# Output product of an attention block in three f16 terms, with z split on VectorE and W_O on GpSimd

## Chip, cores, metric
The kernel runs on one core of a Trainium2 chip. The metric is the device time of one execution in microseconds, the median over the runs. The engines are TensorE (PE), VectorE (DVE), ScalarE (ACT), GpSimd (POOL) and SyncE (SP), which issues most DMAs.

## What is computed
One transformer layer over x of shape (2, 1024, 128), all in f32:

```python
xn = layernorm(x)
q, k, v = einsum(W_Q, xn), einsum(W_K, xn), einsum(W_V, xn)     # 16 heads of 64
attn = softmax(where(causal, k @ q / 8), axis=-1)
z = attn @ v
s = einsum('aeh,bach->bce', W_O, z)                             # the output product
logits = xn @ gate_w + gate_b                                   # 64 experts, top 3, 64 slots each
h = gelu(slots @ w1 + b1); y = h @ w2 + b2
f = sum over the 3 experts of gate * y
out = x + s * silu(f)
```

## The kernel before
**Tiling.** Heads go in pairs (8 of them), so that two heads of 64 fill 128 partitions. A pair has 32 items: batch b (2), row tile i (8 tiles of 128 rows), head h (2). The main loop of each engine, `body(p, kind)`, runs over the 32 steps of a pair; kinds are first (pair 0), second (1), mid (2 to 6), last (7) and end (what pair 7 leaves over).

**A step s.** TensorE computes the scores of item s into PSUM (`scores`, L671 to L674: two f16 products and the mask), then transposes the probabilities of item s - 2 (`transposes`, L688), then does the "small uses" that a table puts in this step (`misc_use`, from L692). VectorE takes the row minimum of the scores (`minima`, L1154), copies the first four transposed blocks to SBUF (L1170, for tiles 4 to 7) and consumes small uses (`consume`, from L1180). ScalarE does the exponential (L866), copies the other blocks (L887), and consumes its part. Each engine works strictly in the order written. Scores of step s need the exponential of step s - 2, as there are two PSUM tiles for scores.

**The small uses** are named by tuples: `("q", b, i)`, `("k", b, i)`, `("v", b, i)` project half i of batch b (for batch 0 already of the next pair); `("rsum", b, g)` transposes the reciprocal sums of rows; `("pv", b, g)` multiplies probabilities and V for four row tiles (g = 0: 16 matmuls of L743, g = 1: 32); `("out", b, g)` is the output product (L752); `("toks"/"tok", e)`, `("up", e)`, `("down", e)` transpose the tokens of a unit of two experts and do its two layers. Batch 1, g = 1 of a pair is left to the next one, steps 1 to 4. The tables FIRST, SECOND, MIDDLE and FINAL, say in which step and order they come. Uses are numbered through, and use n goes to PSUM bank n % 2, `ps_m`: it waits until use n - 2 has been consumed (`misc_done`).

**What is made of z.** "pv" leaves z of 4 x 128 rows, unnormalised, in PSUM. VectorE multiplies it by the reciprocal sums into `z_sb` (L1201). "out" then does four f32 matmuls of 128 columns with `z_sb` as weights and `w_o` moving (L752; each f32 matmul shows as two passes in the profile), and VectorE adds the bank to `s_acc` (L1211).

**W_O.** SyncE loads `w_o` of pair p (`load_wo`, L392) once "out" (1, 1), the last reader of the pair before, has been issued on TensorE.

**GpSimd** scatters the tokens to their expert slots by 48 indirect DMAs (L567), then splits w1 of each of 32 units into a high and a low f16 part (cast L583, subtraction L584), unit u when "up" of unit u - 2 is done; it also makes the low half of the Q, K, V weights of six of the pairs (L573). At the end it gathers expert results by 48 indirect DMAs (L593); sums over them are on VectorE (L1125).

**The end.** SyncE stacks the halves of q and k of a batch by 12 DMAs (`stack`, L401) when all four q and k uses of it are consumed; scores of step 16 wait for them.

## Time and profile before

| | before |
|---|---|
| median of 3 runs | 660.57 us (659.89 to 661.01) |
| profiled execution | 662.64 us, its span from the first to the last instruction 660.5 us |
| granted TensorE clock, mean | 0.98 |
| busy: TensorE, its weight loads | 607.5 us, 409.1 us |
| busy: VectorE, ScalarE, GpSimd | 432.6, 429.3, 207.1 us |
| a middle pair | 75.5 us |

Busy time of TensorE counts the whole latency of a matmul, and matmuls overlap; what one costs in a row of them is the distance from start to start. "Idle before" is the time an engine stood still before an instruction, and what ended it. Granted clock is 1.00 at 2.4 GHz and 0.50 at 1.2 GHz.

### The profile page before, as it was taken

How to read it: one execution, taken by the hardware profiler on the slowest of the kernel's cores; microseconds unless marked ns; L12 is line 12 of the kernel's file. 1: busy time of each engine (PE TensorE's matmuls, PEld its weight loads, DVE VectorE, ACT ScalarE, POOL GpSimd, SP SyncE). 2: the span in 40 equal slices, each digit the busy share in tenths (PEclk: the TensorE clock that was granted, in tenths of full speed). 3: DMA queues.
4: the chain of work that ended last, by engine and by line, in shares of the span. 5: the costliest groups of instructions: out<-in, count | busy, mean ns of one | idle time of the engine just before them, and what ended most of it. 6: DMA issues, size and time to landing. Idle time of an engine off the chain costs nothing.

```text
span 660.5 us, 13631 instructions
## 1 busy us (share of the span) xinstructions
PE 607.5 (92%) x5400; PEld 409.1 (62%) x5400; DVE 432.6 (65%) x805; ACT 429.3 (65%) x1041; POOL 207.1 (31%) x183
## 2 busy tenths in 40 slices
PE   3678999899999999999999999999999999997884
PEld 1546565565767666676766757676766757665452
DVE  7589665665847666675847757575856758464577
ACT  3365756666587748865687757866687756776563
POOL 1100777826120313013130413012130331137772
PEclk9779999999999999999999999999999999998998
DMA  3704823042702646056521647056430556217223
GB/s 91 228 0 97 312 67 80 18 104 73 212 11 65 186 156 179 5 132 236 131 92 32 168 177 209 6 118 247 100 125 12 131 228 169 81 45 207 53 52 85
DMA packets 44848, 77.97 MB, mean 118 GB/s; under 512 B 7464, under 2 KB 22204, under 8 KB 44784
## 3 DMA queue, kind: packets, MB, share of 16 engines
q1 hardware_dynamic: 41712, 72.57, 37.4%
q0 software_dynamic: 3072, 4.52, 2.6%
q8 instruction: 43, 0.70, 0.4%
q14 instruction: 21, 0.17, 0.1%
HBM read 45.29 MB, written 8.39 MB: 81 GB/s over the span
## 4 chain that ended last, share of the span: by engine, by line
PE 64%; DVE 16%; ACT 12%; SPq 3%; issue 3%; DMA 2%; DVEq 0%
PE ps_m L743 17%; PE ps_t L688 13%; PE ps_s L671 6%; ACT probs L866 6%; PE ps_s L672 6%; DVE row_min L1154 5%; PE ps_m L619 4%; PE ps_m L752 4%; PE ps_m L783 3%; SPq L401 3%; ACT probsT L887 3%; PE ps_m L772 3%; DVE parts L1022 2%; PE ps_m L623 2%; PE ps_m L720 2%
## 5 line engine op out<-in xcount | busy, mean ns | idle before, releaser
L866 ACT ACTIVATE probs<-ps_s,row_min 128x128 f32<-128x128 f32 (+7 forms) x256 | 190.4, 744 | 205.0 <-DVE row_min L1154 204.3
L1154 DVE TENSOR_REDUCE row_min<-ps_s 128x1 f32<-128x128 f32 (+7 forms) x256 | 189.9, 751 | 42.6 <-PE ps_s L674 40.1
L688 PE MATMUL ps_t<-ident,probs 128*128 128x128 f32 x1152 | 182.3, 280 | 13.5 <-ACT probsT L887 7.9
L688 PEld LDWEIGHTS ps_t<-ident,probs 128*128 128x128 f32 x1152 | 124.5, 142 | 41.8 <-ACT probsT L887 18.0
L671 PE MATMUL ps_s<-q_hl,k_hh 128*128 128x512 f16 (+3 forms) x384 | 126.7, 330 | 14.2 <-ACT probs L866 8.2
L743 PE MATMUL ps_m<-probsT,v_sb 128*64 128x512 f32 (+3 forms) x768 | 130.9, 490 | 1.0 <-issue 1.0
L672 PE MATMUL ps_s<-q_hl,k_ll 128*128 128x512 f16 (+3 forms) x384 | 120.9, 328 | 0.0
L583 POOL CAST w_hl<-w_sb 128x1024 f16<-128x1024 f32 x32 | 33.2, 1038 | 276.2 <-PE ps_m L772 183.9
L887 ACT ACTIVATE probsT<-ps_t 128x128 f32<-128x128 f32 (+3 forms) x256 | 111.3, 435 | 2.5 <-PE ps_t L688 2.2
L743 PEld LDWEIGHTS ps_m<-probsT,v_sb 128*64 128x64 f32 x768 | 52.7, 137 | 78.4 <-issue 71.0
L1170 DVE COPY probsT<-ps_t 128x512 f32<-128x512 f32 x128 | 87.2, 682 | 6.2 <-PE ps_t L688 5.6
L1022 DVE SCALAR_TENSOR_TENSOR parts<-ps_m,parts 128x512 f16<-128x512 f32 x64 | 42.3, 687 | 57.2 <-ACT parts L827 57.2
L584 POOL TENSOR_TENSOR w_hl<-w_sb,w_hl 128x1024 f16<-128x1024 f32 x32 | 68.3, 2136 | 2.6
L567 POOL DMA_INDIRECT slots_dram<-xn,to_slot x48 | 47.5, 989 | 62.4 <-DVE to_slot L1108 48.1
L671 PEld LDWEIGHTS ps_s<-q_hl,k_hh 128*128 128x128 f16 x384 | 38.6, 101 | 45.4 <-ACT probs L866 12.6
L1201 DVE TENSOR_TENSOR z_sb<-ps_m,rec_rows 128x512 f32<-128x512 f32 x32 | 22.1, 691 | 62.8 <-PE ps_m L743 55.1
L674 PE MATMUL ps_s<-mask,ident_b 128*128 128x128 bf16 x256 | 56.7, 222 | 0.0
L619 PE MATMUL ps_m<-xT_hl,w_hl 128*128 128x512 f16 x192 | 51.3, 395 | 1.7 <-DVE parts L1022 1.0
L866 ACT ACTIVATION_READ_ACCUMULATOR probs<-ps_s,row_min 128x1 f32 x256 | 51.2, 200 | 0.0
L672 PEld LDWEIGHTS ps_s<-q_hl,k_ll 128*128 128x128 f16 x384 | 37.9, 99 | 20.3 <-issue 0.3
L593 POOL DMA_INDIRECT w_sb<-results_dram,from_slot x36 | 36.4, 1011 | 33.1 <-DMA results_dram<-y_sb 22.5
L827 ACT ACTIVATE parts<-ps_m 128x512 f16<-128x512 f32 x64 | 36.8, 603 | 3.9 <-PE ps_m L619 3.8
(95 smaller groups left out, 616.3 us busy)
## 6 DMA issues: line engine op xcount, KB each, us to landing
w_sb<-w2b_in SPq DMA_DIRECT2D x32, 576.0 KB, 7.4
w_sb<-w1b_in SPq DMA_DIRECT2D x32, 516.0 KB, 4.3
q_hl<-parts SPq DMA_DIRECT2D x64, 128.0 KB
k_hh<-parts SPq DMA_DIRECT2D x64, 128.0 KB
k_ll<-parts SPq DMA_DIRECT2D x64, 128.0 KB
slots_dram<-w_sb SPq DMA_DIRECT2D x4, 512.0 KB, 4.1
tok<-slots_dram SPq DMA_DIRECT2D x32, 64.0 KB, 2.2
results_dram<-y_sb SPq DMA_DIRECT2D x32, 64.0 KB, 4.9
```

Of the source, the lines that this page charges most:

```text
L584: pool.tensor_tensor(w1_hl[:, e % 2, 1, :], w1_sb[:, e % 3, 0:2 * HID], w1_hl[:, e % 2, 0, :], ALU.subtract).then_inc(w1_split, 1)
L619: last = pe.matmul(ps_m[bank][:, :], w, x[:, at:at + W4], start=(m == 0), stop=(m == 2))
L671: pe.matmul(o, k_hh[b][:, h, rows], q_hl[b][:, h, cols], start=True, stop=False)
L672: last = pe.matmul(o, k_ll[b][:, h, rows], q_hl[b][:, h, cols], start=False, stop=not has_diagonal)
L674: last = pe.matmul(ps_s[t % 2][:, P * i:n], ident_b[:, :], mask[:, :], start=False, stop=True)
L688: last = pe.transpose(ps_t[n % 2][:, P * (j % GRP):P * (j % GRP) + P], probs[:, t % SLOTS, P * j:P * j + P], ident[:, :])
L743: last = pe.matmul(o[DH * h:DH * h + DH, off:W4], v_sb[b][:, j, DH * h:DH * h + DH], probsT[g][:, h, j, off:W4], start=(j == 0), stop=(j = ...
L866: act.activation(probs[:, t % SLOTS, 0:n], ps_s[t % 2][:, 0:n], ACT.Exp, bias=row_min[:, t % 4:t % 4 + 1], scale=-1.0, accum_out=row_sum[: ...
L887: act.activation(probsT[g][:, h, GRP * g:i + 1, P * (i % GRP):P * (i % GRP) + P], ps_t[n % 2][:, 0:P * m].rearrange("p (a b) -> p a b", b= ...
L1022: dve.scalar_tensor_tensor(out=parts[:, q + 1, cols], in0=ps_m[bank][:, :], scalar=(1.0 if what == "q" else SCALE), in1=parts[:, q, cols], ...
L1154: dve.tensor_reduce(row_min[:, t % 4:t % 4 + 1], ps_s[t % 2][:, 0:P * (i + 1)], AX_X, ALU.min).then_inc(min_ready, 1)
L1170: dve.tensor_copy(probsT[1][:, h, 0:GRP, P * (i % GRP):P * (i % GRP) + P], ps_t[n % 2][:, :].rearrange("p (a b) -> p a b", b=P)).then_inc( ...
```

## The change
Z is split into a high and a low f16 part. VectorE does three operations where it did one: the multiplication into `z_sb` (f32, now one buffer), a copy to f16 (`z_hl[:, g, 0]`) and the subtraction of that from `z_sb` (`z_hl[:, g, 1]`); each waits for the one before (`link`), and only the last frees the bank. GpSimd splits W_O in the same way, once per pair (`split_wo`): pair 0 ahead of the scatter, pairs 1 to 6 ahead of the work on unit 2 of each five, pair 7 after the last unit. "out" waits for `wo_split` in place of `wo_in`, and its four f32 matmuls become twelve f16 ones (high z x high W, high z x low W, low z x high W). The tables SECOND, MIDDLE and FINAL are new; FIRST stays.

```diff
@@ -91,13 +91,13 @@
 
 
 MIDDLE = {
-    1: [("rsum", 1, 1), ("toks", 0)], 3: [("pv", 1, 1)], 4: [("out", 1, 1)], 5: [("q", 1, 0), ("q", 1, 1)],
-    7: [("down", 0), ("v", 1, 0)], 9: [("down", 1)], 11: [("k", 1, 0), ("k", 1, 1)], 12: [("down", 2), ("down", 3)],
-    13: [("v", 1, 1)], 14: [("up", 0), ("rsum", 0, 0)], 15: [("tok", 2), ("pv", 0, 0)], 16: [("out", 0, 0)],
-    17: [("rsum", 0, 1)], 19: [("up", 1), ("tok", 3)], 21: [("down", 4), ("q", 0, 0), ("q", 0, 1)],
-    23: [("k", 0, 0), ("pv", 0, 1)], 24: [("up", 2)], 25: [("out", 0, 1), ("rsum", 1, 0)], 26: [("k", 0, 1)],
-    27: [("pv", 1, 0), ("tok", 4)], 28: [("up", 3)], 29: [("v", 0, 0)], 30: [("up", 4)],
-    31: [("out", 1, 0), ("v", 0, 1)],
+    1: [("rsum", 1, 1)], 2: [("toks", 0)], 3: [("pv", 1, 1), ("v", 1, 0)], 4: [("out", 1, 1)],
+    5: [("q", 1, 0), ("q", 1, 1)], 7: [("down", 0)], 9: [("down", 1)], 11: [("k", 1, 0), ("k", 1, 1)],
+    12: [("down", 2), ("down", 3)], 13: [("rsum", 0, 0), ("v", 1, 1)], 14: [("up", 0)],
+    15: [("tok", 2), ("pv", 0, 0)], 16: [("out", 0, 0)], 17: [("rsum", 0, 1)], 19: [("up", 1), ("tok", 3)],
+    21: [("q", 0, 0), ("q", 0, 1)], 23: [("k", 0, 0), ("pv", 0, 1)], 24: [("up", 2), ("down", 4)],
+    25: [("out", 0, 1), ("rsum", 1, 0)], 26: [("tok", 4), ("k", 0, 1)], 27: [("pv", 1, 0)],
+    28: [("v", 0, 0), ("up", 3)], 30: [("up", 4)], 31: [("out", 1, 0), ("v", 0, 1)],
 }
 
 FIRST = {
@@ -109,21 +109,20 @@
 }
 
 SECOND = {
-    1: [("rsum", 1, 1)], 2: [("q", 1, 0)], 4: [("q", 1, 1), ("pv", 1, 1)], 8: [("out", 1, 1)], 10: [("k", 1, 0)],
-    11: [("k", 1, 1), ("v", 1, 0)], 12: [("rsum", 0, 0)], 15: [("pv", 0, 0)], 16: [("v", 1, 1)], 17: [("toks", 0)],
-    18: [("out", 0, 0), ("rsum", 0, 1)], 19: [("up", 0), ("tok", 2)], 20: [("up", 1)],
-    21: [("q", 0, 0), ("q", 0, 1)], 23: [("k", 0, 0), ("pv", 0, 1)], 25: [("up", 2)], 26: [("tok", 3), ("k", 0, 1)],
-    27: [("rsum", 1, 0), ("out", 0, 1)], 28: [("up", 3)], 29: [("tok", 4), ("v", 0, 0)],
-    30: [("up", 4), ("pv", 1, 0)], 31: [("v", 0, 1), ("out", 1, 0)],
+    1: [("rsum", 1, 1)], 2: [("q", 1, 0)], 4: [("q", 1, 1), ("pv", 1, 1)], 6: [("out", 1, 1)], 10: [("k", 1, 0)],
+    11: [("k", 1, 1), ("v", 1, 0)], 12: [("rsum", 0, 0), ("v", 1, 1)], 13: [("pv", 0, 0)],
+    17: [("toks", 0), ("rsum", 0, 1)], 19: [("up", 0), ("tok", 2)], 20: [("up", 1)], 21: [("q", 0, 0), ("q", 0, 1)],
+    23: [("pv", 0, 1), ("k", 0, 0)], 24: [("up", 2), ("out", 0, 0)], 26: [("tok", 3), ("k", 0, 1)],
+    27: [("rsum", 1, 0)], 28: [("tok", 4), ("pv", 1, 0), ("v", 0, 0)], 29: [("up", 3)],
+    30: [("up", 4), ("v", 0, 1)], 31: [("out", 1, 0), ("out", 0, 1)],
 }
 
 FINAL = {
-    1: [("toks", 5), ("rsum", 1, 1)], 3: [("pv", 1, 1), ("down", 0)], 4: [("q", 1, 0), ("down", 1)],
-    6: [("up", 5), ("down", 2), ("q", 1, 1)], 7: [("down", 3)],
-    8: [("up", 6), ("down", 4), ("out", 1, 1), ("down", 5)], 9: [("down", 6)], 11: [("k", 1, 0)], 12: [("k", 1, 1)],
-    13: [("v", 1, 0), ("rsum", 0, 0)], 15: [("pv", 0, 0)], 16: [("v", 1, 1)], 19: [("rsum", 0, 1)],
-    22: [("out", 0, 0)], 23: [("pv", 0, 1)], 26: [("out", 0, 1)], 27: [("rsum", 1, 0)], 28: [("pv", 1, 0)],
-    31: [("out", 1, 0)],
+    1: [("rsum", 1, 1), ("toks", 5)], 3: [("pv", 1, 1)], 4: [("down", 0), ("out", 1, 1), ("q", 1, 0), ("down", 1)],
+    5: [("q", 1, 1)], 6: [("up", 5)], 7: [("down", 2), ("down", 3), ("up", 6), ("down", 4)],
+    8: [("down", 5), ("down", 6)], 9: [("k", 1, 0), ("rsum", 0, 0)], 11: [("v", 1, 0), ("k", 1, 1)],
+    12: [("pv", 0, 0)], 13: [("v", 1, 1)], 23: [("out", 0, 0)], 24: [("rsum", 0, 1)], 25: [("pv", 0, 1)],
+    26: [("out", 0, 1), ("rsum", 1, 0)], 28: [("pv", 1, 0)], 31: [("out", 1, 0)],
 }
 
 
@@ -208,6 +207,7 @@
         w_qkv = sb("w_qkv", [P, 3, P])
         w_hl = sb("w_hl", [P, 2, 3, P], F16)
         w_o = sb("w_o", [P, D])
+        w_o_hl = sb("w_o_hl", [P, 2, D], F16)
 
         parts = sb("parts", [P, 4, S], F16)
         q_hl = [sb(f"q_hl{b}", [P, 2, S], F16) for b in range(B)]
@@ -222,7 +222,8 @@
         rec_wide = sb("rec_wide", [P, 2, 2 * GRP, DH])
         probsT = [sb(f"probsT{g}", [P, 2, GRP * (g + 1), W4]) for g in range(2)]
         rec_rows = sb("rec_rows", [P, 2, W4])
-        z_sb = sb("z_sb", [P, 2, W4])
+        z_sb = sb("z_sb", [P, W4])
+        z_hl = sb("z_hl", [P, 2, 2, W4], F16)
 
         tok = sb("tok", [P, 3, D])
         w1_sb = sb("w1_sb", [P, 3, W1_ROW])
@@ -295,6 +296,8 @@
         w_high = sem("w_high")
         w_split = sem("w_split")
         wo_in = sem("wo_in")
+        wo_high = sem("wo_high")
+        wo_split = sem("wo_split")
         stacked = [sem(f"stacked{b}") for b in range(B)]
         hi_ready = sem("hi_ready")
         scores_ready = sem("scores_ready")
@@ -559,6 +562,13 @@
             pool.wait_ge(xn_ready, TILES)
             pool.memset(s_acc[:, :, :], 0.0).then_inc(acc_zero, 1)
 
+            def split_wo(pair):
+                pool.wait_ge(wo_in, 16 * (pair + 1))
+                pool.tensor_copy(w_o_hl[:, 0, :], w_o[:, :]).then_inc(wo_high, 1)
+                pool.wait_ge(wo_high, pair + 1)
+                pool.tensor_tensor(w_o_hl[:, 1, :], w_o[:, :], w_o_hl[:, 0, :], ALU.subtract).then_inc(wo_split, 1)
+
+            split_wo(0)
             pool.wait_ge(zero_filled, 64)
             pool.wait_ge(routed, 1)
             for t in range(TILES):
@@ -574,6 +584,8 @@
 
             for u in range(E // 2):
                 e = unit_slot(u)
+                if e == 2:
+                    split_wo(1 + u // MID_FFN)
                 if u == 2 or u > MID_FFN and e == 3 and u // MID_FFN < LAST - 1:
                     low_weights(2 + u // MID_FFN)
                 pool.wait_ge(w1_in[e], 16 * (u // MID_FFN + 1))
@@ -584,6 +596,7 @@
                 pool.tensor_tensor(w1_hl[:, e % 2, 1, :], w1_sb[:, e % 3, 0:2 * HID], w1_hl[:, e % 2, 0, :],
                                    ALU.subtract).then_inc(w1_split, 1)
 
+            split_wo(LAST)
             for e in range(MID_FFN):
                 pool.wait_ge(y_stored[e], 16 * (PAIRS - 2 + (e < LAST_FFN)))
             for q in range(QUARTERS):
@@ -746,11 +759,12 @@
                     if what == "out":
                         _, b, g = use
                         wait_misc_done(pe, p, kind, ("pv", b, g))
-                        if fresh(pe, wo_in, 16 * p if b and g else 16 * (p + 1)):
-                            pe.wait_ge(wo_in, 16 * p if b and g else 16 * (p + 1))
+                        if fresh(pe, wo_split, p if b and g else p + 1):
+                            pe.wait_ge(wo_split, p if b and g else p + 1)
                         for i in range(GRP):
-                            last = pe.matmul(o[:, P * i:P * i + P], z_sb[:, g, P * i:P * i + P], w_o[:, :],
-                                             start=True, stop=True)
+                            for m, (z, w) in enumerate(((0, 0), (0, 1), (1, 0))):
+                                last = pe.matmul(o[:, P * i:P * i + P], z_hl[:, g, z, P * i:P * i + P],
+                                                 w_o_hl[:, w, :], start=(m == 0), stop=(m == 2))
                         return last
                     e = use[1]
                     e, own = e % MID_FFN, e
@@ -1198,7 +1212,9 @@
                         _, b, g = use
                         wait_misc_done(dve, p, kind, ("rsum", b, g))
                         wait_misc_ready(dve, p, kind, use)
-                        dve.tensor_tensor(z_sb[:, g, :], ps_m[bank][:, :], rec_rows[:, g, :], ALU.mult).then_inc(
+                        link(dve.tensor_tensor(z_sb[:, :], ps_m[bank][:, :], rec_rows[:, g, :], ALU.mult))
+                        link(dve.tensor_copy(z_hl[:, g, 0, :], z_sb[:, :]))
+                        dve.tensor_tensor(z_hl[:, g, 1, :], z_sb[:, :], z_hl[:, g, 0, :], ALU.subtract).then_inc(
                             misc_done[bank], 1)
                     elif what == "out":
                         _, b, g = use

```

## Rows read from the trace of the kernel before
**Rows 1.** The page, part 1: busy time of each engine.
```profile
PE 607.5 (92%) x5400; PEld 409.1 (62%) x5400; DVE 432.6 (65%) x805; ACT 429.3 (65%) x1041; POOL 207.1 (31%) x183
```

**Rows 2.** Windows: length, busy PE, PEld, DVE, ACT, POOL, PE clock, DMA share, GB/s.
```profile
304.86:380.33 75.47, 74.42 (x696) 50.97 (x697) 49.02 (x83) 52.58 (x129) 16.69 (x11) 1.00 0.45 131
...
603.40:607.00 3.60, 3.60 (x28) 3.53 (x29) 1.11 (x4) 1.92 (x5) 2.69 (x4) 0.54 0.59 154
```

**Rows 3.** Forms of lines, whole span: busy us, mean ns, idle before.
```profile
L1170 DVE COPY probsT<-ps_t 128x512 f32<-128x512 f32 x128 | 87.2, 682 | 6.2 <-PE ps_t L688 5.6
...
L584 POOL TENSOR_TENSOR w_hl<-w_sb,w_hl 128x1024 f16<-128x1024 f32 x32 | 68.3, 2136 | 2.6
...
L752 PE MATMUL ps_m<-w_o,z_sb 128*128 128x128 f32 x256 | 34.3, 277 | 2.2 <-DVE z_sb L1201 2.2
...
L1233 DVE TENSOR_TENSOR y_sb<-ps_m,w_sb 128x128 f32<-128x128 f32 x32 | 8.7, 285 | 7.0 <-PE ps_m L783 6.9
```

**Rows 4.** Timeline of TensorE, pair 2: start us, us, engine, line, operation.
```profile
210.35 0.83 PE L623 MATMUL ps_m<-w_hl,xT_hl 128*128 128x128 f16 x12
211.02 0.38 PE L671 MATMUL ps_s<-q_hl,k_hh 128*128 128x512 f16 x1
...
219.25 1.06 PE L752 MATMUL ps_m<-w_o,z_sb 128*128 128x128 f32 x8
220.15 0.22 PE L671 MATMUL ps_s<-q_hl,k_hh 128*128 128x128 f16 x1
```

**Rows 5.** Timeline of VectorE near the end: two linked operations.
```profile
648.18 0.68 DVE L1140 TENSOR_TENSOR xn<-xn,s_acc 128x512 f32<-128x512 f32 x1
648.90 0.69 DVE L1144 TENSOR_TENSOR xn<-xn,parts 128x512 f32<-128x512 f32 x1
```

**Rows 6.** Timeline of TensorE, pair 4, steps 4 and 8.
```profile
340.83 0.34 PE L671 MATMUL ps_s<-q_hl,k_hh 128*128 128x384 f16 x1
...
341.85 1.13 PE L752 MATMUL ps_m<-w_o,z_sb 128*128 128x128 f32 x8 [0.24 <-DVE z_sb L1201]
...
348.43 0.39 PE L671 MATMUL ps_s<-q_hl,k_hh 128*128 128x512 f16 x1
```

**Rows 7.** Timeline of VectorE, pair 4, steps 3 to 7.
```profile
341.01 0.69 DVE L1201 TENSOR_TENSOR z_sb<-ps_m,rec_rows 128x512 f32<-128x512 f32 x1 [4.75 <-PE ps_m L743]
...
343.02 0.69 DVE L1211 TENSOR_TENSOR s_acc<-ps_m,s_acc 128x512 f32<-128x512 f32 x1 [0.85 <-PE ps_m L752]
...
346.88 1.28 DVE L1154 TENSOR_REDUCE row_min<-ps_s 128x1 f32<-128x512 f32 x2
```

**Rows 8.** Timeline of VectorE, pair 2, step 15.
```profile
218.38 0.69 DVE L1201 TENSOR_TENSOR z_sb<-ps_m,rec_rows 128x512 f32<-128x512 f32 x1
```

**Rows 9.** Timeline of TensorE, pair 3, first instruction of step 25.
```profile
312.29 0.38 PE L671 MATMUL ps_s<-q_hl,k_hh 128*128 128x512 f16 x1
```

**Rows 10.** Timeline of VectorE, pair 3, steps 23 to 28.
```profile
310.72 0.69 DVE L1201 TENSOR_TENSOR z_sb<-ps_m,rec_rows 128x512 f32<-128x512 f32 x1 [2.69 <-PE ps_m L743]
...
320.57 0.69 DVE L1201 TENSOR_TENSOR z_sb<-ps_m,rec_rows 128x512 f32<-128x512 f32 x1
...
321.56 1.09 DVE L1154 TENSOR_REDUCE row_min<-ps_s 128x1 f32<-128x896 f32 x1
```

**Rows 11.** Waits, whole span: us in total, times, longest.
```profile
PE ps_t L688 <- ACT probsT L887: 7.9, 19, 1.0
...
PE ps_m L752 <- DVE z_sb L1201: 2.2, 6, 0.9
```

**Rows 12.** Timeline of TensorE, last pair, step 16.
```profile
603.38 0.23 PE L671 MATMUL ps_s<-q_hl,k_hh 128*128 128x128 f16 x1 [2.69 <-DMA k_ll<-parts]
```

**Rows 13.** Timeline of GpSimd: first and last of 48 gathers.
```profile
587.08 1.06 POOL L593 DMA_INDIRECT w_sb<-results_dram,from_slot  x1 [22.47 <-DMA results_dram<-y_sb]
...
648.45 1.28 POOL L593 DMA_INDIRECT w_sb<-results_dram,from_slot  x1 [0.30 <-issue]
```

**Rows 14.** Timeline of VectorE: the last weighted sum.
```profile
654.49 1.13 DVE L1125 SCALAR_TENSOR_TENSOR xn<-w_sb,gate,xn 128x128 f32<-128x128 f32 x4
```

## Prediction, on record before the change was built

> **What bounds the kernel now.** I read the page's engine shares first: TensorE is busy 92% of the span, VectorE and ScalarE 65% each, GpSimd 31% [rows 1]. Then the windows: one middle pair lasts 75.47 us with TensorE busy for 74.42 of them at the full granted clock (1.00, which is the 2.4 GHz level) [rows 2]. Five such pairs follow each other, so whatever shortens or lengthens one counts five times. Work removed from TensorE there pays only if no wait takes its place. The forms of line 752 give the work that the change attacks: 256 passes (eight in each of 32 uses) [rows 3]. The timeline of TensorE gives what a use costs in the queue. Starts, not durations, are to be compared, since matmuls overlap: from the first pass of an output use (219.25) to the next instruction (220.15) are 0.90 us; from the first pass of a V projection, which is twelve f16 passes of 128 columns with weights loaded as the new output product has them (210.35), to the next (211.02) are 0.67 us [rows 4].
>
> Last I read the order of events around the four head outputs of a pair, because "out" waits for z and z is made on VectorE.
>
> **TensorE's part.** Eight passes become twelve f16 ones: 0.90 - 0.67 = 0.23, and I take 0.22 us saved in each use, as other uses show 0.89. 32 x 0.22 = 7.1 us if all of it lay on the path.
>
> **GpSimd's part.** Splitting W_O is one cast and one subtraction of 128x128. The subtraction of 128x1024 takes 2.14 us [rows 3], so both together cost between 0.3 and 0.6 us, eight times. GpSimd idles for most of a middle pair (16.69 of 75.47 us busy [rows 2]). The new wait on W_O stands ahead of the weight split of unit 2, whose own release comes only with the first "up" at step 14; W_O is loaded after "out" of step 4 and is needed at step 16. Behind that wait stand only that unit's split and the Q, K, V low half. Cost nothing; if that cover were gone, 0.6 us per pair.
>
> **VectorE's part.** Where z was one operation (0.69 us from PSUM), it is now three in a chain, each linked to the one before. Two linked operations of this shape start 0.72 us apart, where the first lasts 0.68, so a link costs 0.04 [rows 5]. The subtraction is like those: 0.69. The copy f32 to f16 within SBUF isn't in the trace: at least 0.29, what the same engine takes for a quarter of the columns, at most 0.68, as the copy of this size out of PSUM [rows 3]. I take 0.45, a little under the middle. Added latency: 0.04 + 0.45 + 0.04 + 0.69 = 1.22 us (bounds 1.06 and 1.45). This is five times what TensorE saves, and it delays two things: the "out" that waits for z, and every row minimum queued behind it on VectorE.
>
> The Trainium skill (VectorE: DVE Perf Modes, "The perf-mode tier table") says that an f32 copy within SBUF runs at twice the rate of a subtraction. By its formula for fixed cost, an estimate is (256 + 151) / 0.96 = 424 ns; no row here shows it. The sum would fall by 0.03 per place.
>
> **The middle pair, place by place.**
> (A) pv(1,1) at step 3, out(1,1) at step 4. TensorE leaves pv at 340.83; z runs from 341.01 and out starts at 341.85, already late by about 0.4 us since TensorE had 0.6 us of work between [rows 6, 7]. Afterwards z is ready 1.22 later. V(1,0) (0.67 us), placed between, doesn't help what follows: VectorE adds out into the sum (343.02) before the minimum of the next tile, ScalarE's exponential and its Q halves follow that, then the minima at 346.88, and scores of step 8 (348.43) wait for the exponential made from these [rows 6, 7]. The whole chain moves by 1.22 - 0.22 (shorter out) = 1.0; I take +0.9 us, as small gaps give a little back. Bounds: +0.7 with the fast copy, +1.2 with the slow one.
> (D) pv(0,0) at step 15, out(0,0) at step 16: neither moves. z runs 218.38 to 219.07 and out starts at 219.25, without a stall to speak of [rows 4, 8]. Afterwards out starts 1.22 later: 1.22 - 0.22 = +1.0 us, and behind it TensorE has no idle time until the next long pv in which it could be made good. Bounds +0.8 and +1.2.
> (B) pv(0,1) at step 23, out(0,1) at step 25. In between stands "up 2", and now also "down 4" (moved from step 21, the same work). Uses alternate between two PSUM banks, and down 4 comes two uses after pv(0,1), so it waits for the end of the z chain: z starts at 310.72 [rows 10] and will be ready at 310.72 + 0.69 + 1.22 + 0.15 (from z's end to the start of out at A) = 312.8, while TensorE is through "up 2" at 312.29 [rows 9]. Stall 0.5, less 0.22: +0.3.
> (C) pv(1,0) at step 27, out(1,0) at step 31: out isn't late, but this is where tiles are widest and VectorE is fullest; the minimum of 896 columns follows z directly (320.57, 321.56) [rows 10], and TensorE's transposes wait here for ScalarE's copies behind the exponentials [rows 11]. V(0,0) and token 4, placed a step earlier, cover part. Between -0.2 (all covered) and +0.8 (the chain's 1.22 less a token's 0.23 and the out); nearer the covered end, +0.1.
> Sum of a middle pair: 0.9 + 1.0 + 0.3 + 0.1 = +2.3 us, five pairs +11.5 us.
>
> **First and second pair.** The first keeps its order; three outs save 0.7 us. VectorE is the busier engine there. pv(1,0) and its out stand one step apart (28, 29), which gives a stall of some 0.6, and pv(0,0) falls where TensorE already waits for VectorE, up to 1.2. Net +1.0. In the second, out(0,0) and out(0,1) move far behind their pv: 0.9 saved, about as much lost behind pv(1,1) and pv(0,0). Net 0.
>
> **Last pair and end.** K(1,1) moves from step 12 to 11 and V(1,1) from 16 to 13. TensorE now idles 2.69 us at 603.38 for the stacked K halves [rows 12], and its granted clock is 0.54 in the 3.6 us after (mostly the 1.2 GHz level, after that idle stretch), where the middle pair has 1.00 [rows 2]. K's transfers start 1.5 us earlier, V(1,1) fills 0.67, and with a short wait the slow stretch may vanish (about 1.3): 3.5 us at best. But the results are gathered by 48 indirect DMAs of GpSimd, 1.3 us apart, from 587.08 to 649.7 [rows 13]; the last weighted sum (654.49) [rows 14] cannot come much before 652, and their start moves only by the one step by which down 6 comes earlier (1 us). At the very end the z chain lies bare on VectorE's path: +1.2. Net -2.5 us, between -4 and +1.
>
> **Sum.** 11.5 + 1.0 + 0 - 2.5 = +10.0 us. The profiled execution has a span of 660.5 us and took 662.64 (2.1 us lie around the span); the median of the three runs shown is 660.57, 0.3% under it. I add to the median: 670.6 us.
>
> **The rivals.**
> *The saving stands* (25%). If the uses placed anew hide the longer z, all 7.1 us come, and the last pair's 2.5 with them: 651 us; with half the stalls hidden, 658. For it: every pair has uses between pv and out, and TensorE stood idle for z only in six places, 2.2 us in all [rows 11]. Against: in D nothing was moved, and A is bound by a chain, not by TensorE's load.
> *The orders balance* (7%): middle pairs unchanged within 0.2 us, 660 us.
> *A port shared with GpSimd* (12%), on the slow side. Mechanism: copy and subtraction read and write SBUF alone, while GpSimd issues indirect DMAs 1.00 us long every 1.30 us [rows 13], through pair 0 and most of pair 1 and in the last pair. If either operation waits for such a one, 8 chains with 1 us each come on top: 678 us. It decides once a chain meets GpSimd's work; in the middle pairs they don't meet, GpSimd's splits end before z. The Trainium skill (SBUF — State Buffer, "Who interferes with whom") states just this lock, for two-input operations and fast copies. No row of before shows an operation made longer in this way.
> *The f16 passes aren't cheaper* (1%), being bound by loading weights: the V projection speaks against it [rows 4]; 677 us.
> *As summed* (55%): 665 to 675.
>
> **Numbers.** Slower by over 0.2% (1.3 us, about what a measurement of this kernel can tell from no change): 0.55 + 0.12 + 0.01 = 0.68. Same 0.07. Faster 0.25. The likeliest case's own range is 665 to 675. The range for 8 in 10 must take in part of the faster case and the slow copy (five pairs with some 0.7 more: 674): 656 to 676.
>
> **What would show it.** Middle pairs of 77 to 78 us; a wait of line 752 (now three terms) for z in each of them of over 0.5 us at A and over 1 us at D; twelve f16 passes in 0.67 us; z chain of 1.8 to 2.0 us; no longer idle time on GpSimd that someone waits for; the wait at the stacked K halves of the last pair under 1.5 us. It would be wrong if middle pairs stay at 75.5 or fall, which would say that TensorE's stalls at A and D are given back before the next long pv, or that the chain on VectorE is much shorter.

## The result and the profile after

The changed kernel takes 685.07 us (median of 4 runs, 684.37 to 685.33), the kernel before 660.79 beside it. The ratio is 1.035, 95% interval 1.033 to 1.038: slower by 24 us, where the forecast was 10 us slower, in a range that ended at 676. The profiled execution took 684.37 us with a span of 682.6, against 660.5 before: 22.1 us more in the two traces, which I account for below.

The page of the changed kernel, part 1, answers to [rows 1]:

```profile
PE 603.4 (88%) x5528; PEld 397.7 (58%) x5528; DVE 467.1 (68%) x869; ACT 430.2 (63%) x1041; POOL 213.2 (31%) x199
```

TensorE is busy for 4.1 us less and yet the span is longer, so its idle time grew by 26 us. VectorE has 34.5 us more, in 64 more instructions. The view of windows shows one middle pair (pair 3, from the first pass of pv(1,1) to that of the next):

```profile
266.07:345.32 79.25, 74.38 (x710) 49.79 (x710) 53.50 (x90) 52.73 (x129) 16.90 (x14) 1.00 0.43 124
```

79.25 us against 75.47 in [rows 2], TensorE busy for the same 74.4 at the same clock of 1.00: each middle pair has 3.8 us of new idle time. The forms show the price of each added operation (columns as in [rows 3]):

```profile
L766 PE MATMUL ps_m<-w_o_hl,z_hl 128*128 128x128 f16 x384 | 26.4, 219 | 12.8 <-DVE z_hl L1217 8.1 <-issue 4.7
...
L1217 DVE TENSOR_TENSOR z_hl<-z_sb,z_hl 128x512 f16<-128x512 f32 x32 | 22.2, 694 | 1.1
L1215 DVE TENSOR_TENSOR z_sb<-ps_m,rec_rows 128x512 f32<-128x512 f32 x32 | 22.1, 691 | 40.3 <-PE ps_m L756 40.1
...
L1216 DVE CAST z_hl<-z_sb 128x512 f16<-128x512 f32 x32 | 14.2, 443 | 1.1
...
L569 POOL TENSOR_TENSOR w_o_hl<-w_o,w_o_hl 128x128 f16<-128x128 f32 x8 | 3.4, 429 | 0.6
L567 POOL CAST w_o_hl<-w_o 128x128 f16<-128x128 f32 x8 | 2.3, 292 | 52.7 <-DMA w_o<-wo_in 52.7
```

The copy takes 0.44 us on average (0.43 in all but two of 32), the subtraction 0.69, as forecast. The "issue" behind line 766 is the same wait for z in place D, as the timeline below shows. The waits of TensorE (us in total, times, longest) answer to [rows 11]. Out waits for z in 10 places with 8.1 us, but the scores (line 684) now wait 13.6 us for exponentials against 8.2 before (last row, of the kernel before), the transposes (line 701) wait 30 times for ScalarE's copies against 19, and the wait of line 632 is new:

```profile
PE ps_s L684 <- ACT probs L880: 13.6, 16, 3.1
...
PE ps_t L701 <- ACT probsT L901: 9.8, 30, 1.2
PE ps_t L701 <- DVE probsT L1184: 8.4, 12, 1.5
PE ps_m L766 <- DVE z_hl L1217: 8.1, 10, 2.1
...
PE ps_m L632 <- POOL w_hl L583: 5.3, 6, 1.0
```

```profile
PE ps_s L671 <- ACT probs L866: 8.2, 10, 2.7
```

In the kernel before, TensorE had not waited for GpSimd's low half of the Q, K, V weights. From here on a middle pair is read in four segments, from one long pv to the next; they are the starts of pv(1,1), (0,0), (0,1), (1,0) and the next (1,1) in the timeline of TensorE. Of the changed kernel, pair 3 (start, duration):

```profile
266.07 0.65 PE L756 MATMUL ps_m<-probsT,v_sb 128*64 128x512 f32 x2
...
298.68 0.65 PE L756 MATMUL ps_m<-probsT,v_sb 128*64 128x512 f32 x2
...
313.01 0.65 PE L756 MATMUL ps_m<-probsT,v_sb 128*64 128x512 f32 x2
...
327.69 0.65 PE L756 MATMUL ps_m<-probsT,v_sb 128*64 128x512 f32 x2
...
345.32 0.65 PE L756 MATMUL ps_m<-probsT,v_sb 128*64 128x512 f32 x2
```

Of the kernel before, the same pair:

```profile
259.63 0.65 PE L743 MATMUL ps_m<-probsT,v_sb 128*64 128x512 f32 x2
...
291.33 0.65 PE L743 MATMUL ps_m<-probsT,v_sb 128*64 128x512 f32 x2
...
304.79 0.65 PE L743 MATMUL ps_m<-probsT,v_sb 128*64 128x512 f32 x2
...
318.07 0.65 PE L743 MATMUL ps_m<-probsT,v_sb 128*64 128x512 f32 x2
...
335.09 0.65 PE L743 MATMUL ps_m<-probsT,v_sb 128*64 128x512 f32 x2
```

Segment A (pv(1,1) to pv(0,0)) lasts 32.61 us here, D 14.33, B 14.68 and C 17.63; before it was 31.70, 13.46, 13.28 and 17.02. They bear the names of the forecast's places, as the z chain of each falls in it. The same starts in every kernel that ran give this table (us; a segment is that of a usual middle pair and can differ by 0.02 from one to the next; "pair" is the mean of the five middle ones, whose lengths differ by under 0.2 us in every kernel but e6o):

| kernel | A | D | B | C | pair | median run |
|---|---|---|---|---|---|---|
| before | 31.71 | 13.46 | 13.28 | 17.01 | 75.48 | 660.8 |
| after | 32.62 | 14.33 | 14.68 | 17.63 | 79.26 | 685.1 |
| e1: split, old order | 32.60 | 14.33 | 14.44 | 17.89 | 79.25 | 691.0 |
| e2: new order, f32 | 31.99 | 13.44 | 14.60 | 17.34 | 77.37 | 669.4 |
| e3: after, down 4 back | 32.63 | 14.34 | 14.68 | 17.64 | 79.27 | 684.8 |
| e4: one z operation, old order | 31.42 | 13.23 | 13.28 | 16.90 | 74.81 | 658.0 |
| e5: chain, f32, old order | 32.89 | 14.63 | 14.44 | 18.00 | 79.97 | 696.6 |
| e5a: queue only | 31.95 | 14.30 | 14.44 | 18.00 | 78.69 | 689.2 |
| e9: queue, copy only | 31.70 | 13.56 | 13.71 | 17.27 | 76.25 | 670.8 |
| e6o: GpSimd's split, old order | 33.32 | 15.21 | 13.28 | 16.89 | 78.98 | 678.8 |
| e6: the same, outs later | 32.67 | 13.94 | 13.83 | 16.89 | 77.34 | 671.1 |
| e8: the same, filled | 32.23 | 14.16 | 13.28 | 16.90 | 76.54 | 668.1 |
| e10: only the last pair's order | 31.71 | 13.46 | 13.28 | 17.01 | 75.46 | 659.3 |
| e11: e10, far outs in f16 | 31.71 | 13.46 | 13.28 | 16.91 | 75.35 | 659.0 |

(In e6o one of the five pairs is 1.4 us longer than the rest; its segments above are of a usual one.) The kernel before was measured again beside each group of runs: 662.3 us beside e1 to e4, 661.6 beside e5, e5a, e6o and e6, 662.6 beside e8 to e11. Ratios are against these, so a ratio is the safer number where two medians of different groups are close. One of e5's five executions, in the slow state, took 1232 us and is left out of its ratio.

### The profile page after: what moved, and what is told of

It reads as the page before. It is cut to its first block, busy times and chain, and to the rows that moved or that the text cites. A ratio compares the mean times of both kernels' runs of the same rounds, so it can differ in the third digit from the quotient of the medians.

```text
span 682.6 us, 13965 instructions
## 1 busy us (share of the span) xinstructions
PE 603.4 (88%) x5528; PEld 397.7 (58%) x5528; DVE 467.1 (68%) x869; ACT 430.2 (63%) x1041; POOL 213.2 (31%) x199
## 4 chain that ended last, share of the span: by engine, by line
PE 39%; DVE 23%; issue 13%; ACT 11%; POOL 10%; DMA 1%; SPq 1%; POOLq 0%; DVEq 0%
PE ps_m L756 14%; DVE row_min L1168 8%; ACT probs L880 6%; POOL slots_dram L577 6%; PE ps_t L701 6%; PE ps_s L684 4%; PE ps_s L685 3%; PE ps_m L797 3%; PE ps_m L632 3%; ACT probsT L901 3%; POOL w_hl L596 2%; DVE z_sb L1215 2%; DVE z_hl L1217 2%; DVE parts L1036 2%; PE ps_m L766 1%
## 5 line engine op out<-in xcount | busy, mean ns | idle before, releaser
L701 PE MATMUL ps_t<-ident,probs 128*128 128x128 f32 x1152 | 185.2, 281 | 20.4 <-ACT probsT L901 9.8
L684 PE MATMUL ps_s<-q_hl,k_hh 128*128 128x512 f16 (+3 forms) x384 | 126.5, 330 | 16.9 <-ACT probs L880 13.6
L1215 DVE TENSOR_TENSOR z_sb<-ps_m,rec_rows 128x512 f32<-128x512 f32 x32 | 22.1, 691 | 40.3 <-PE ps_m L756 40.1
```

The lines of the kernel that those rows point to most:

```text
L684: pe.matmul(o, k_hh[b][:, h, rows], q_hl[b][:, h, cols], start=True, stop=False)
L701: last = pe.transpose(ps_t[n % 2][:, P * (j % GRP):P * (j % GRP) + P], probs[:, t % SLOTS, P * j:P * j + P], ident[:, :])
```

## Experiments

**e1 and e2: each half of the change alone.** e1 is the changed kernel with the three tables as they were; e2 is the kernel before with the new ones. In short, of e1:

```diff
 MIDDLE = {
-    1: [("rsum", 1, 1)], 2: [("toks", 0)], 3: [("pv", 1, 1), ("v", 1, 0)], 4: [("out", 1, 1)],
+    1: [("rsum", 1, 1), ("toks", 0)], 3: [("pv", 1, 1)], 4: [("out", 1, 1)], 5: [("q", 1, 0), ("q", 1, 1)],
...
```

> The three f16 terms in the old order of the uses. Theory 1 (the two operations more on VectorE are the cost; 1.2 us at each head output): about 675 us, middle pairs of 77.6 to 78.2 us; from pv(0,0) to pv(0,1) about 14.4 us against 13.46 before and 14.33 plus down 4's 1.03 after; no wait of q(0,0) (line 632) for GpSimd's low half of the Q, K, V weights. Theory 2 (the new order, above all down 4 moved from ahead of q(0,0) to behind up 2, is what costs beyond the forecast): the same 675, since 9 to 10 us of the 24 come from the order. Rival (the split is the whole cost and the order is neutral): 685, middle pairs of 79.2. Rival (the new order had hidden something of the chain): over 687.

> The new order of the uses with the old float32 output product. Theory 2 (the order costs by itself: q(0,0) waits for GpSimd's low weights about 0.9 us in each middle pair, and down 4 waits for a bank): 664 to 668 us, middle pairs about 76.3, and the wait of line 632 for GpSimd's low half appears, 0.8 to 1.2 us, in each of them. Rival (the order is neutral or good by itself, only the longer chain makes it bad): 657 to 661, no such wait over 0.3 us. Both agree that no second cost of z is seen here.

e1 measured 690.95 us (ratio 1.044, 1.039 to 1.049), e2 669.43 (1.011, 1.007 to 1.015). Both theories had expected 675 of e1; it is slower than the whole change. Of e2, Theory 2 had 664 to 668 with middle pairs of 76.3: the wait at the low weights is there (1.0 us in each), but the time lies above and the pairs take 77.4. So the chain costs far more than I had worked out, and the new order wins some of it back. And the two don't add: in a middle pair the split alone brings +3.8 us, the order alone +1.9, both together +3.8. The order earns its gain elsewhere. From one pv(1,1) to the next, the last pair takes 82.58 us before, 79.87 in e2, 85.56 in e1 and 81.99 in the changed kernel; the second pair 73.02, 75.19, 76.61 and 75.89. These are single traces, and these two pairs scatter more than the middle ones: with the uses and z of the kernel before, the second pair took 72.87 to 73.98 us in six traces.

**e3: one move of the order undone.** Down 4 stood ahead of q(0,0) before and covered GpSimd's work; was its move the missed cost?

```diff
 MIDDLE = {
...
-    21: [("q", 0, 0), ("q", 0, 1)], 23: [("k", 0, 0), ("pv", 0, 1)], 24: [("up", 2), ("down", 4)],
+    21: [("down", 4), ("q", 0, 0), ("q", 0, 1)], 23: [("k", 0, 0), ("pv", 0, 1)], 24: [("up", 2)],
```

> The changed kernel with one use put back: down 4 stands ahead of q(0,0) at step 21 of the middle pairs again, instead of behind up 2 at step 24. Theory 2: q(0,0)'s wait for the low weights goes (about 1.0 us a pair) and down 4's wait for a bank with it (0.3): 679 us, middle pairs of 78.0 to 78.3. Rival (the wait only moves on to the next chain, the minima of the tile behind it): 684 to 685, middle pairs still 79.2.

684.80 us, all four segments as after to 0.01 us: the rival holds. The waits of e3 say why:

```profile
PE ps_m L733 <- ACT rec_wide L909: 6.2, 5, 1.2
...
PE ps_m L632 <- POOL w_hl L583: 0.2, 1, 0.2
```

The wait for the weights is gone from the middle pairs and one of 1.2 us stands in its place, at the row sums (1,0) behind out(0,1). TensorE's use of 1.0 us fills one hole or the other; the hole that it leaves is as long. Something else sets when the next pv comes.

**e4: the chain taken away.** Old order, TensorE's and GpSimd's part as in the change, but z made by one operation that writes float16. This kernel leaves the low half of z out and uses the high one twice, so that TensorE's passes stay twelve.

```diff
-                            for m, (z, w) in enumerate(((0, 0), (0, 1), (1, 0))):
+                            for m, (z, w) in enumerate(((0, 0), (0, 1), (0, 0))):
...
-                        link(dve.tensor_tensor(z_sb[:, :], ps_m[bank][:, :], rec_rows[:, g, :], ALU.mult))
-                        link(dve.tensor_copy(z_hl[:, g, 0, :], z_sb[:, :]))
-                        dve.tensor_tensor(z_hl[:, g, 1, :], z_sb[:, :], z_hl[:, g, 0, :], ALU.subtract).then_inc(
+                        dve.tensor_tensor(z_hl[:, g, 0, :], ps_m[bank][:, :], rec_rows[:, g, :], ALU.mult).then_inc(
```

> The old order with z made in one VectorE operation that writes float16 at once; the third term is computed from the high half again in place of the low, which isn't made. So TensorE has its twelve f16 passes and GpSimd its split, but the chain has its old length. Theory 1: TensorE's saving now shows, 653 to 656 us, middle pairs of 74.5 to 74.8; the difference to the same order with the full chain is then its cost, 20 us. Rival (the twelve passes cost more in place than eight, by their weight loads, or the W_O split makes out wait): 660 or more.

657.97 us (0.994, 0.992 to 0.996). A middle pair of 74.81 is as Theory 1 had it; the whole is 2 us above its band. So TensorE's saving exists but is small: 0.67 us in a middle pair where 4 x 0.22 = 0.88 was the work removed, nothing of it in B. GpSimd's split of W_O is in this kernel too, so it isn't what costs. Against e1, which differs by the chain alone, the time is 691.0 - 658.0 = 33 us for 32 chains: 1.03 us each. In the four segments it is 1.18, 1.10, 1.16 and 0.99 for about 1.2 us of added VectorE work each. In the old order no place hides it.

**e5 and e5a: waiting for z, or standing in the queue?** e5 puts only the chain into the kernel before. e5a lets z go at once, waits for its own z and then does the copy and the subtraction, whose results nobody reads:

```diff
-                        dve.tensor_tensor(z_sb[:, g, :], ps_m[bank][:, :], rec_rows[:, g, :], ALU.mult).then_inc(
-                            misc_done[bank], 1)
+                        dve.tensor_tensor(z_sb[:, g, :], ps_m[bank][:, :], rec_rows[:, g, :], ALU.mult).then_inc(
+                            misc_done[bank], 1)
+                        wait_misc_done(dve, p, kind, use)
+                        link(dve.tensor_copy(z_hl[:, 0, :], z_sb[:, g, :]))
+                        dve.tensor_tensor(z_hl[:, 1, :], z_sb[:, g, :], z_hl[:, 0, :], ALU.subtract)
```

> The kernel before with only the longer chain: z is made, copied to float16 and its low half subtracted on VectorE, out waits for the last of the three, but the product stays the old float32 one and GpSimd splits no W_O. Theory 1 (the chain is the whole cost, about 1.1 us at each of 32 head outputs): 694 to 700 us, middle pairs of 79.8 to 80.2. Rival (GpSimd's split of W_O or the twelve passes carry part of the cost): under 690, middle pairs under 79.

> As the run before, but z's event is raised by the first operation, so out and the bank don't wait for the copy and the subtraction: nobody reads what these write. They only take 1.2 us of VectorE's time ahead of the next row minimum. Theory 1a (what counts is that row minima, reciprocals and copies queue behind the chain on VectorE): the cost stays at the places where out is far behind (pv(0,1), pv(1,0)) and in part at the others: 680 to 690 us, middle pairs 77.7 to 79. Rival 1b (only out's own wait counts): 662 to 666, middle pairs up to 76. The forecast on record had 0.3 and 0.1 us for the two places where out is far behind, which is 1b's reading there.

e5: 696.55 us (1.052, 1.050 to 1.055), as Theory 1 had it; its profiled execution was a long one (703.13 us), but its middle pairs of 79.97 lie 0.7 above e1's, which is TensorE's saving again. e5a: 689.18 us (1.043, 1.040 to 1.045): with nobody waiting for the two operations, 27.6 of e5's 34.9 us remain (both over the 661.6 us beside them). Time and middle pairs (78.69) lie in Theory 1a's bands, and 1b, only the wait of out counts, is out. In B and C it costs what e5 costs, in D 0.84 of 1.17; only in A most of it (0.94 of 1.18) is out's own wait.

How the delay reaches TensorE in B is seen in e5a, pair 3. VectorE, then ScalarE, then TensorE (start, duration, idle before):

```profile
319.96 0.69 DVE L1202 TENSOR_TENSOR z_sb<-ps_m,rec_rows 128x512 f32<-128x512 f32 x1 [2.69 <-PE ps_m L744]
320.69 0.43 DVE L1205 CAST z_hl<-z_sb 128x512 f16<-128x512 f32 x1
321.15 0.69 DVE L1206 TENSOR_TENSOR z_hl<-z_sb,z_hl 128x512 f16<-128x512 f32 x1
321.76 0.82 DVE L1155 TENSOR_REDUCE row_min<-ps_s 128x1 f32<-128x640 f32 x1
322.50 0.19 DVE L1178 RECIPROCAL row_rec<-row_sum 128x8 f32<-128x8 f32 x1
...
322.61 0.79 ACT L867 ACTIVATE probs<-ps_s,row_min 128x640 f32<-128x640 f32 x1 [6.07 <-DVE row_min L1155]
...
323.40 0.59 ACT L888 ACTIVATE probsT<-ps_t 128x512 f32<-128x512 f32 x1
323.88 0.63 ACT L896 ACTIVATE rec_wide<-row_rec 128x512 f32<-128x512 f32 x1
...
324.65 0.63 PE L721 MATMUL ps_m<-ident,rec_wide 128*128 128x128 f32 x4 [1.01 <-ACT rec_wide L896]
```

ScalarE had been idle for 6.07 us (4.89 in the kernel before), waiting for the minimum that stands behind the subtraction and starts 1.80 us after z does. From there on exponential, copy and widening follow each other without a gap, and TensorE waits 1.01 us for the last. In the kernel before, the same minimum starts 0.63 us after z does (310.72 [rows 10]):

```profile
311.35 0.82 DVE L1154 TENSOR_REDUCE row_min<-ps_s 128x1 f32<-128x640 f32 x1
...
313.47 0.63 ACT L895 ACTIVATE rec_wide<-row_rec 128x512 f32<-128x512 f32 x1
...
314.24 0.63 PE L720 MATMUL ps_m<-ident,rec_wide 128*128 128x128 f32 x4
```

There the row sums start 0.14 us after ScalarE's operation ends, directly behind out, with no wait shown: TensorE's and ScalarE's chains were level to about a tenth of a microsecond. That is what the old order was: no slack in B.

**e9: less than half the dose.** As e5a, without the subtraction.

```diff
-                        link(dve.tensor_copy(z_hl[:, 0, :], z_sb[:, g, :]))
-                        dve.tensor_tensor(z_hl[:, 1, :], z_sb[:, g, :], z_hl[:, 0, :], ALU.subtract)
+                        dve.tensor_copy(z_hl[:, 0, :], z_sb[:, g, :])
```

> As the run with the queue alone (e5a), with the copy only: after z, whose event is raised at once, VectorE makes one copy of it (0.43 us) that nobody reads, and no subtraction. If VectorE has no slack at these places the cost follows the time taken: e5a lost 3.2 us in each middle pair for 4 times 1.16 us, so 4 times 0.47 would lose 1.1 to 1.4 us: middle pairs 76.6 to 76.9, about 671 us. Rival (there is slack of about half a microsecond before anyone waits): middle pairs 75.5 to 75.8, 661 to 664 us, and the cost would be a threshold's, not a slope's.

670.80 us (1.013, 1.010 to 1.016), the first expectation's 671; middle pairs of 76.25, between the two expectations. By segments each is right somewhere: 0.45 us more on VectorE costs nothing in A, 0.10 in D, 0.43 in B and 0.26 in C, where 1.16 had cost 0.24, 0.84, 1.16 and 0.99. So the slack of VectorE's queue can be read off: some 0.9 us in A, 0.3 in D, none in B, 0.2 in C.

**e6o, e6 and e8: the chain taken out of VectorE's queue.** In the middle pairs VectorE makes z alone and GpSimd, mostly idle there, both halves; the other pairs have z and out of the kernel before. The new work in GpSimd's program:

```diff
+            def split_z(p, b, g):
+                n = z_number(p, b, g)
+                wait_misc_done(pool, p, "mid", ("pv", b, g))
+                pool.tensor_copy(z_hl[:, 0, :], z_sb[:, g, :]).then_inc(z_high, 1)
+                pool.wait_ge(z_high, n)
+                pool.tensor_tensor(z_hl[:, 1, :], z_sb[:, g, :], z_hl[:, 0, :], ALU.subtract).then_inc(z_split, 1)
...
+                        if fresh(pe, z_split, z_number(p, b, g)):
+                            pe.wait_ge(z_split, z_number(p, b, g))
```

> Old order. In the middle pairs z is made by one VectorE operation, GpSimd (idle there) makes both float16 halves of it (about 1.7 us by its two operations of 1024 columns, 1.04 and 2.13 us, halved), and out is the three-term product, waiting for GpSimd; in the other pairs z and out are as in the kernel before. So the chain before out is longer than in the changed kernel (by 0.6 us), but none of it is in VectorE's queue. Theory 1a: the places where out is far behind cost nothing, only the two where it is near do: middle pairs 76.5 to 78.5, 666 to 676 us. Rival 1b (out's wait is what counts): middle pairs over 79, 680 or more. Rival (VectorE and GpSimd hold each other up in SBUF): the z, minimum and copy operations of VectorE grow longer than 0.7 us beside GpSimd's.

678.82 us (1.027, 1.024 to 1.031). Here out's wait stands alone. B and C, where out is far, are as in e4 (13.28 and 16.89); A and D lose 1.9 and 2.0 us against e4. Forms and one wait of e6o:

```profile
L584 POOL TENSOR_TENSOR z_hl<-z_sb,z_hl 128x512 f16<-128x512 f32 x20 | 23.1, 1157 | 1.6
...
L798 PE MATMUL ps_m<-w_o_hl,z_hl 128*128 128x128 f16 x240 | 16.6, 219 | 20.0 <-POOL z_hl L584 20.0
...
L582 POOL CAST z_hl<-z_sb 128x512 f16<-128x512 f32 x20 | 12.2, 610 | 91.0 <-DVE z_sb L1247 91.0
```

GpSimd needs 1.77 us for both, and ten outs wait 2.0 us each on average: two in each middle pair. Time and pairs (78.98) came out above Theory 1a's bands (to 676 and 78.5), a little under 1b's, since I had put A and D too low; it is B and C at their short lengths that speak for 1a. The third rival falls: beside GpSimd's work VectorE's z operations last at most 0.69 us and its minima what they lasted before.

> As the run before, with the middle pairs' outs moved behind the longer chain: out(1,1) from step 4 to the head of step 5, out(0,0) from 16 to 18, out(0,1) from 25 to 26. Theory 1a: both the queue and the wait are gone, middle pairs 74.6 to 75.3, 655 to 659 us, faster than the kernel before (by 20 outs times 0.22 us at best). Rival (an out moved a step brings a new stall at the bank or the minima behind it): 661 to 668.

```diff
-    4: [("out", 1, 1)], 5: [("q", 1, 0), ("q", 1, 1)],
+    5: [("out", 1, 1), ("q", 1, 0), ("q", 1, 1)],
...
-    16: [("out", 0, 0)], 17: [("rsum", 0, 1)],
+    17: [("rsum", 0, 1)], 18: [("out", 0, 0)],
...
-    25: [("out", 0, 1), ("rsum", 1, 0)], 26: [("k", 0, 1)],
+    25: [("rsum", 1, 0)], 26: [("out", 0, 1), ("k", 0, 1)],
```

671.14 us (1.015, 1.013 to 1.017), a miss: I had expected 655 to 659, and the rival's 661 to 668 was too low as well. Moving out(0,1) by one step turned a free place into one of 0.55 us. In step 4, where out(1,1) had been, TensorE now waits for the exponential; e6's timeline:

```profile
269.44 0.34 PE L707 MATMUL ps_s<-q_hl,k_hh 128*128 128x384 f16 x1 [1.05 <-ACT probs L912]
...
270.55 0.83 PE L798 MATMUL ps_m<-w_o_hl,z_hl 128*128 128x128 f16 x12 [0.32 <-POOL z_hl L584]
```

An out taken from its step leaves its 0.7 us as a hole there, and still arrives before its z. e8 fills the hole with V(1,0) and restores B (against e6):

```diff
-    5: [("out", 1, 1), ("q", 1, 0), ("q", 1, 1)], 7: [("down", 0), ("v", 1, 0)],
+    4: [("v", 1, 0)], 5: [("out", 1, 1), ("q", 1, 0), ("q", 1, 1)], 7: [("down", 0)],
...
-    17: [("rsum", 0, 1)], 18: [("out", 0, 0)],
+    17: [("rsum", 0, 1), ("out", 0, 0)],
...
-    25: [("rsum", 1, 0)], 26: [("out", 0, 1), ("k", 0, 1)],
+    25: [("out", 0, 1), ("rsum", 1, 0)], 26: [("k", 0, 1)],
```

> As the version with GpSimd's split and later outs (e6, 671 us), where TensorE waited at the places that the outs had left: now V(1,0) stands in step 4 where out(1,1) was (from step 7), out(0,0) goes to 17 and out(0,1) back to 25. B and C then cost what they did with GpSimd's split in the old order (13.28 and 16.89 us), A and D are to lose half of their stalls: middle pairs 76.2 to 76.8, 665 to 668 us. Rival (V(1,0) is then missing in step 7 and its stall comes there): middle pairs 77 or more.

668.08 us (1.008, 1.005 to 1.010), at the upper end of what I expected, middle pairs of 76.54 as expected, and still slower than before.

**e10 and e11: what is worth keeping.** e10 is the kernel before with the changed table of the last pair alone. e11 adds the f16 product with GpSimd's halves for the two far outs of a middle pair, where it is free:

```diff
-                        if kind != "mid":
+                        if kind != "mid" or b == g:
```

> The kernel before, float32 product and all, with only the changed order of the last pair. In the run of the new order alone this pair took 2.7 us less (79.87 against 82.58 us from one pv(1,1) to the next). Theory (it is that table, not what stands ahead of it): 657 to 659 us, faster than the kernel before. Rival (the gain was the gathers' and the clock's scatter, or needs the middle pairs' new order ahead of it): 660 to 662.

> The run before (new order of the last pair), and in the middle pairs the two outs that stand far behind their pv, (0,1) and (1,0), as three f16 terms with GpSimd making the halves of z; the near ones, (1,1) and (0,0), keep the float32 product and one operation for z. By the segments measured so far this gains 0.1 us in a middle pair over the run before: 656.5 to 658.5 us. Rival (the far outs' waits or VectorE's queue make B or C longer): 659 or more.

e10: 659.32 us (0.995, 0.993 to 0.997). e11: 659.04 (0.995, 0.993 to 0.996). Both beat the kernel before by half a per cent, over the 0.2% bound. The last pair of e10 takes 80.13 us, 2.45 less. In the traces with this table and without the chain (e2, e10, e11) it takes 79.9 to 80.8 us; with the old table and without VectorE's chain (before, e4, e6o, e6, e8) 81.5 to 83.2. So it is shorter in every one of them, and the size of the gain is known to about 1 us. e11's middle pairs are 0.11 shorter than e10's, as forecast; between the two kernels that is no difference a run can show. Both medians lie a few tenths above my band. For e11 that is where its rival began (659 or more), but B and C, which the rival would have lengthened, are 13.28 and 16.91, no longer than in e10.

## Why the forecast was wrong

**The sum, against the trace.** In us of span, forecast and measured: first pair +1.0 and +1.4; second 0 and +2.9; five middle pairs +11.5 and +18.9; last pair -3.7 and -0.6; from pv(1,1) of the end on, +1.2 and +1.1. These make +23.7, against +10.0; the part ahead of the first pv was 1.6 us shorter in this execution (63.4 us; it took 64.0 to 65.8 in the others, whatever the kernel), which gives the 22.1 between the spans.

**TensorE's part** had the right work and the wrong worth. Out takes 0.68 us from start to start (273.93 to 274.61) where I had 0.67. But even without a chain (e4) a middle pair gains 0.67, not 0.88, and the whole kernel some 4 us by its ratio of 0.994 (0.992 to 0.996), not 7.

**The chain's length** was right: 0.69, 0.43 and 0.69 us with links of 0.03, 1.18 us more than before, where I had 1.22. By the estimate from the Trainium skill (VectorE: DVE Perf Modes, "The perf-mode tier table", with its fixed term from "The TRN2 errata — SBUF-src ops pay a fixed extra latency per instruction") the copy should take 424 ns; the trace agrees, with 426 to 427 ns for all but two of 32.

**Place A and place D** came out as forecast: +0.9 and +1.0 forecast, +0.91 and +0.87 measured. (The 0.4 us by which I had out late before in A is a wait of 0.24 in [rows 6]; the sum doesn't use it.) Of place D the timeline shows the wait (VectorE's subtraction, then out):

```profile
302.36 0.69 DVE L1217 TENSOR_TENSOR z_hl<-z_sb,z_hl 128x512 f16<-128x512 f32 x1
...
303.15 0.83 PE L766 MATMUL ps_m<-w_o_hl,z_hl 128*128 128x128 f16 x12 [0.94 <-issue]
```

But D was right in part by luck, through a cancellation. The table of the changed kernel takes down 4 away there, 1.03 us of TensorE's work, and the segment didn't get shorter by it: q(0,0) waited for GpSimd's low weights instead (GpSimd, then TensorE):

```profile
308.28 0.91 POOL L583 TENSOR_TENSOR w_hl<-w_qkv,w_hl 128x384 f16<-128x384 f32 x1 [8.26 <-ACT w_hl L833]
...
309.34 1.02 PE L632 MATMUL ps_m<-xT_hl,w_hl 128*128 128x512 f16 x4 [1.00 <-POOL w_hl L583]
```

I had called that move neutral, "the same work". With the float32 product it isn't (e2: the order alone costs 1.9 us a pair, of it 1.3 in B, where down 4 went, with nothing back in D). Under the split it is: with down 4 put back (e3) no segment changes.

**Places B and C are the step that failed.** The forecast gave them +0.3 and +0.1, on the ground that "out isn't late" and that tokens and V placed earlier cover part. Measured: +1.40 and +0.62, and in the old order, where nothing was moved, +1.16 and +0.88 (e1). I had named the queue behind the chain ("every row minimum queued behind it on VectorE") and then priced it only in A. In B I priced down 4's wait for a bank and left out the minimum at 311.35, which stands right behind z, and the exponential, the widening and the row sums behind it. In C I saw that the minimum follows directly and took the end of the bound nearest to "covered", against my own upper end of 0.8. Five times 1.6 us were missed here. e5a and e6o show it from both sides: the queue without the wait costs all of B and C, the wait without the queue costs none.

**The second pair** was to come out even, with 0.9 us won by outs moved far behind their pv. The split in the old order costs 3.6 there, the new order alone 2.2, both 2.9. Which waits of that pair take it was not taken apart, and stays open; by the middle pairs, moving out away gives nothing back where the minimum is what is late.

**The last pair.** Its order brings 2.5 us by itself (e10), where the forecast's net of -2.5, with +1.2 at the end, needs 3.7, more than the 3.5 that its own text calls the best. And I had given chains nothing here except at the end, while the four of this stretch cost about 3 (e1: 85.56 against 82.58). In the changed kernel's trace the slow stretch did not vanish; TensorE waits 0.9 us less for the stacked halves, and then runs as slowly as before (timeline, then window, answering to [rows 12] and the second row of [rows 2]):

```profile
624.96 0.29 PE L684 MATMUL ps_s<-q_hl,k_hh 128*128 128x128 f16 x1 [1.83 <-DMA k_ll<-parts]
```

```profile
624.96:628.56 3.60, 3.60 (x21) 3.54 (x22) 1.56 (x5) 1.81 (x7) 2.69 (x4) 0.53 0.63 165
```

A granted clock of 0.53 after 1.83 us of idle time, 0.54 after 2.69. But e3, whose last pair is the same program, shows it gone (timeline, then window):

```profile
625.79 0.23 PE L684 MATMUL ps_s<-q_hl,k_hh 128*128 128x128 f16 x1 [1.18 <-DMA k_ll<-parts]
```

```profile
625.79:629.39 3.60, 3.55 (x30) 2.78 (x30) 2.45 (x6) 3.18 (x11) 2.69 (x4) 1.00 0.58 160
```

There the wait was 1.18 us, the clock stayed at 1.00, and the pair took 80.21 us, 1.8 less than in the changed kernel's trace: 2.4 less than before. So the -0.6 above is that of one execution, and the forecast's step (a short wait, no slow stretch) can come true with this very table. The execution of e3 as a whole is no shorter (684.80 us against 685.07), as its trace's part ahead of the first pv took 1.4 us more. Why the pair gains 2.5 in e10, where the wait is 2.33 us and the clock falls to 0.60, isn't shown by a run of its own; K's and V's earlier places are the candidates that the forecast named.

**The rivals.** That the saving stands, or that the orders balance, fell with the result itself, 24 us slower. That f16 passes aren't cheaper fell with e4, faster than the kernel before, and with 0.68 us from start to start. That GpSimd's port would bring a microsecond at each of 8 chains fell in size: the two copies that stand out took 0.68 instead of 0.43, and the subtraction never over 0.74. One of the two (VectorE), and GpSimd beside it:

```profile
616.75 0.68 DVE L1216 CAST z_hl<-z_sb 128x512 f16<-128x512 f32 x1
617.46 0.69 DVE L1217 TENSOR_TENSOR z_hl<-z_sb,z_hl 128x512 f16<-128x512 f32 x1
```

```profile
616.20 1.00 POOL L606 DMA_INDIRECT w_sb<-results_dram,from_slot  x1 [0.30 <-issue]
617.51 1.52 POOL L606 DMA_INDIRECT w_sb<-results_dram,from_slot  x1 [0.30 <-issue]
```

GpSimd's indirect DMA issued beside the subtraction took 1.52 where its neighbours take 1.00. The Trainium skill (SBUF — State Buffer, "Who interferes with whom") has the two engines share a pair of ports; the trace agrees in kind, with half a microsecond in all for VectorE's two copies. The forecast said that no row of before shows an operation made longer; one of its own does, on GpSimd's side: the last gather took 1.28 us [rows 13] beside two VectorE operations on SBUF alone [rows 5], where the usual one takes 1.00.

**The range** left out what its own bounds gave. The upper ends of A, D and C (1.2, 1.2 and 0.8) with B's 0.3 make 3.5 us a middle pair, 6 us more than forecast over five: 677 us, just outside the range before any miss in the second and the last pair.

## What to carry to other kernels

Where a pipeline has been ordered until its busiest engine is nearly always busy in the steady part (98% here), an engine beside it can have next to no slack either, whatever its busy share says (65% for VectorE here): 1.16 us more in its queue cost 0.84 to 1.16 us at three places of four. Price an added operation by what stands *behind* it in its engine's queue, not by the wait of the one who needs its result, and do it at every place, those with a distant consumer too. Here, splitting an operand to save 0.2 us of TensorE cost nothing only where the halves came from an engine with nothing queued behind, and where the consumer was already far; and even there it gained 0.1 us a middle pair, which no median shows.

## What was not expected of the hardware

GpSimd makes the two halves of 128x512 in 0.61 + 1.16 us where VectorE takes 0.43 + 0.69. Its operations of twice the size take 1.04 and 2.14 us, so each has a part of about 0.18 us that doesn't shrink with the size (2 x 0.61 - 1.04, 2 x 1.16 - 2.14). The clock's fall in the last pair isn't fixed to the program: in before, after, e1, e2, e4, e10 and e11 TensorE waited 1.83 to 3.36 us for the stacked halves, and the 3.6 us behind had a granted clock of 0.53 to 0.72; in e3 it waited 1.18 us, and they had 1.00. What else was unexpected lay in the order of the work.
